# Score matmuls on 64x32 tiles of the array, and whole fp32 weights for the first tiles of a layer

## What was changed

The queries are copied to a plain transposed buffer `qT`, one ScalarE copy of 128 partitions in place of two of 64. One score matmul now covers one head and one window: 64 rows by 32 columns of the array, at tile position (64 * odd, 32 * g), eight positions in turn, even heads into one PSUM bank and odd heads into the other. There are 64 of them for a tile, and the semaphores of both banks rise at the end of all. Both masks are put in the banks first. The buffer of probabilities is laid out by odd and even heads, so the weighted values wait for both halves.

The first 2, 3 and 2 tiles of a layer are projected to keys, queries and values by one fp32 matmul with whole weights and whole x. Rounding of keys and queries stays at the end of the layer before (at the end of the step); the rests are made in steps 0, 2 and 4, two chunks each, the rounding of the values in step 3. VectorE's add of the hidden result comes later in its step and waits for the values' projection too. Memset of `qbd` goes away.

```diff
-    qbd = sb("qbd", [P, PAIRS, 4, 2, WIN])
-    pT = sb("pT", [P, 8, 4, 2, WIN])
+    qT = sb("q_T", [P, PAIRS, P])
+    pT = sb("pT", [P, 2, 4, 4, 2, WIN])
...
+    def whole_weights(a, n):
+        return a.index % (2 * POS) < (2, 3, 2)[n]
+    def new_weights(s, at):
+        layer = (s - at) // (2 * POS)
+        return layer if (s - at) % (2 * POS) == 0 and 0 <= layer < DEPTH else None
...
             def project(a, b, chunk):
+                if whole_weights(a, chunk // 2):
+                    return nc.tensor.matmul(bank(b), tokens((0, P), a.seq, a.pos), weights(chunk), start=True, stop=True)
...
-            def scores(t, half):
-                nc.tensor.matmul(bank(S_BANK + half), ident16[:, :], wide(tile_of(masks, t.pos), 2),
-                                 start=True, stop=False, skip_group_check=True)
-                for quad in (2 * half, 2 * half + 1):
-                    for win in range(WINDOWS):
-                        block_at = (quad % 2) * WINDOWS + (win % 2) * 2 + win // 2
-                        for side in range(2):
-                            h2, rows = 2 * quad + side, 64 * side
-                            last = nc.tensor.matmul(
-                                bank(S_BANK + half)[rows:rows + 64, block_at * KEYS:(block_at + 1) * KEYS],
-                                qbd[:, h2, win].rearrange("p a i -> p (a i)"),
-                                kT[t.seq][:, h2, WIN * win:WIN * win + KEYS],
-                                start=False, stop=(win == WINDOWS - 1), skip_group_check=True,
-                                tile_position=(0, rows))
-                last.then_inc(s_done, 1)
+            def put_mask(t, half):
+                nc.tensor.matmul(bank(S_BANK + half), ident16[:, :], wide(tile_of(masks, t.pos), 2),
+                                 start=True, stop=False, skip_group_check=True)
+            def scores(t):
+                for four in range(2):
+                    for win in range(WINDOWS):
+                        block_at = 4 * four + (win % 2) * 2 + win // 2
+                        for g in range(4):
+                            h2 = 4 * four + g
+                            for odd in range(2):
+                                rows = slice(64 * odd, 64 * odd + 64)
+                                last = nc.tensor.matmul(
+                                    bank(S_BANK + odd)[WIN * g:WIN * g + WIN, block_at * KEYS:(block_at + 1) * KEYS],
+                                    qT[rows, h2, WIN * win:WIN * win + WIN],
+                                    kT[t.seq][rows, h2, WIN * win:WIN * win + KEYS],
+                                    start=False, stop=(win == WINDOWS - 1), skip_group_check=True,
+                                    tile_position=(64 * odd, WIN * g))
+                                if four == 1 and win == WINDOWS - 1 and g == 3:
+                                    last.then_inc(s_done, 1)
...
                 if t.live:
                     pe.wait_ge(tk_out, t.index * 2 + 2)
-                    scores(t, 0)
+                    put_mask(t, 0)
                     pe.wait_ge(tq_out, t.index * 2 + 2)
-                    scores(t, 1)
+                    put_mask(t, 1)
+                    scores(t)
...
             def queries_out(t, j):
                 act.wait_ge(tq_done, t.index * 2 + j + 1)
-                for half in range(2):
-                    rows = slice(64 * half, 64 * half + 64)
-                    last = nc.scalar.activation(
-                        qbd[rows, 4 * j:4 * j + 4, :, half, :],
-                        bank(T_BANKS[1])[rows, :].rearrange("p (h w i) -> p h w i", w=WINDOWS, i=WIN),
-                        ACT.Copy)
-                last.then_inc(tq_out, 1)
+                nc.scalar.activation(qT[:, 4 * j:4 * j + 4, :],
+                                     bank(T_BANKS[1]).rearrange("p (h t) -> p h t", t=P),
+                                     ACT.Copy).then_inc(tq_out, 1)
...
                     keys_out(t, 1)
+                    queries_out(t, 1)
...
-                if t.live:
-                    queries_out(t, 1)
...
+                for n, done in enumerate((k_done, q_done, v_done)):
+                    if new_weights(a.index, 2 * n) is not None:
+                        rest_of_weights(new_weights(a.index, 2 * n), range(2 * n, 2 * n + 2), done)
```

More of the change, by code:

```diff
@@ L242, in _ @@
             nc.gpsimd.tensor_copy(resident["ident16"][:, :], ident[:, :]).then_inc(const_ready, 1)
-            nc.gpsimd.memset(resident["qbd"][:, :, :, :, :], 0.0).then_inc(const_ready, 1)
-            nc.gpsimd.memset(resident["pT"][:, :, :, :, :], 0.0).then_inc(const_ready, 1)
+            nc.gpsimd.memset(resident["pT"][:, :, :, :, :, :], 0.0).then_inc(const_ready, 1)
             pool.wait_ge(resident["small_loaded"], SMALL_LOADED)
@@ L372, in _ @@
                                      scale=gam[:, 0:1], bias=bet[:, 0:1]).then_inc(turned_out, 1)
-            act.wait_ge(const_ready, 8)
+            act.wait_ge(const_ready, 7)
             for j in range(NB):
@@ L582, in phase_two @@
     masks, first, ident16 = (env["resident"][k] for k in ("masks", "first", "ident16"))
-    qbd, pT = env["resident"]["qbd"], env["resident"]["pT"]
+    qT, pT = env["resident"]["qT"], env["resident"]["pT"]
     loads, small_loaded = env["resident"]["loads"], env["resident"]["small_loaded"]
@@ L674, in run @@
         for s in range(-1, TILES + 6):
[L675 to L680, removed]
+            step(Tile(s // 2, s % 2))
+    def whole_weights(a, n):
[3 more added lines that the diff above has]
+        return layer if (s - at) % (2 * POS) == 0 and 0 <= layer < DEPTH else None
     def so_far(a):
@@ L762, in _ @@
             sp.wait_ge(w_split, W_CHUNKS)
+            sp.wait_ge(v_done, 4)
             load_wkq(1)
@@ L773, in start_of_layer @@
                     sp.wait_ge(w_split, (l + 1) * W_CHUNKS)
+                    sp.wait_ge(v_done, (l * 2 * POS + 2) * 2)
                     load_wkq(l + 1)
@@ L832, in normalise, with step @@
                                             ALU.mult).then_inc(hat, 1)
-            def step(a, new_kq=None, round_v=None, split_v=None):
+            def step(a):
                 nxt, m, t = a.lag(-1), a.lag(2), a.lag(3)
@@ L913, in project, with weights_ready @@
                 return nc.tensor.matmul(bank(b), lo, w_hi[:, columns], start=False, stop=True)
+            def weights_ready(a, n):
+                if whole_weights(a, n):
+                    if n < 2:
+                        pe.wait_ge(wkq_in, (a.layer + 1) * 32)
+                    else:
+                        pe.wait_ge(wv_in, (a.layer + 1) * 16)
+                else:
+                    pe.wait_ge(w_split, a.layer * W_CHUNKS + 2 * n + 2)
             def turn(dst, src):
@@ L957, in probabilities, with values, step @@
                 last.then_inc(pt_done, 1)
-            def values(o, half):
-                pe.wait_ge(pt_out, o.index * 2 + half + 1)
-                for h2 in range(4 * half, 4 * half + 4):
+            def values(o):
+                pe.wait_ge(pt_out, o.index * 2 + 2)
+                for h2 in range(PAIRS):
                     for parity, val in enumerate((vs[o.seq], vn[o.seq])):
                         for odd in range(2):
-                            h = 2 * h2 + odd
-                            out = bank(2 + half)[64 * odd:64 * odd + 64, (h2 % 4) * P:(h2 % 4 + 1) * P]
+                            h, i = 2 * h2 + odd, 2 * (h2 // 4) + parity
+                            out = bank(2 + h2 // 4)[64 * odd:64 * odd + 64, (h2 % 4) * P:(h2 % 4 + 1) * P]
                             out = out.rearrange("p (v w i) -> p v w i", w=2, i=WIN)
                             last = nc.tensor.matmul(out[:, :, parity, :], val[:, h * DH:(h + 1) * DH],
-                                                    pT[:, 2 * (h // 4) + parity, h % 4, :, :],
+                                                    pT[:, odd, i, h2 % 4, :, :],
                                                     start=True, stop=True, skip_group_check=True,
                                                     tile_position=(0, 64 * odd))
-                last.then_inc(pv_done, 1)
-            def step(a, new_kq=None, round_v=None, split_v=None):
+                    if h2 % 4 == 3:
+                        last.then_inc(pv_done, 1)
+            def step(a):
                 t, o = a.lag(3), a.lag(4)
@@ L980, in step @@
                     pe.wait_ge(x_split, a.index + 1)
-                    pe.wait_ge(w_split, a.layer * W_CHUNKS + 2)
+                    weights_ready(a, 0)
                     wait(pe, k_squared, a.index * 2)
@@ L999, in project_q @@
                         wait(pe, q_turned, a.index)
-                        pe.wait_ge(w_split, a.layer * W_CHUNKS + 4)
+                        weights_ready(a, 1)
                     project(a, 2 + j, 2 + j).then_inc(q_done, 1)
@@ L1032, in step @@
                     pe.wait_ge(tk_out, t.index * 2 + 2)
```

(35 more changed lines are left out.)

## The program it belongs to

```python
qkv = x @ Wqkv                                # 128 -> 3 * 1024, 16 heads of 64
q = l2norm(q) * qs                            # k likewise; then rotary tables
sim = einsum('bhwie,bhwje->bhwij', bq, bk2) * QK_SCALE   # window of 32 queries, 64 keys
sim = where(mask, -max, sim)
attn = softmax(sim, -1)
out = einsum('bhwij,bhwje->bhwie', attn, bv2)
x = out @ Wo + x
x = ffn(x) + x                                # layer norm, 128 -> 2 * 341, gelu gate, 341 -> 128
```

## Baseline

| | before |
|---|---|
| median of 3 runs | 1879.15 us (1878.95 to 1881.62) |
| the profiled execution | 1874.92 us, its span 1873.1 us |
| PE busy (matmul) | 1684.1 us, 90% of the span |
| PEld busy (weight load) | 1330.5 us, 71% |
| DVE busy | 1533.0 us, 82% |
| ACT busy | 1366.2 us, 73% |
| POOL busy | 1469.5 us, 78% |
| mean granted TensorE clock | 0.965 of full speed |

### Profiler output for the unedited kernel

How to read it: one execution, slowest core, us unless ns; L and a number is a source line. 1 busy time by engine, 2 the same in 40 slices (tenths; PEclk the granted TensorE clock), 3 DMA queues, 4 the chain that set the end, 5 groups by cost and what they waited for, 6 DMA issues and landing times. The chain is left out here.

```text
span 1873.1 us, 47653 instructions
## 1 busy us (share of the span) xinstructions
PE 1684.1 (90%) x18608; PEld 1330.5 (71%) x18608; DVE 1533.0 (82%) x2890; ACT 1366.2 (73%) x2486; POOL 1469.5 (78%) x1497
## 2 busy tenths in 40 slices
PE   6854699999999989999989999989999989999984
PEld 2323577777777877877777778777777777787773
DVE  5986788887888888888888888888888888888854
ACT  4012678877878778788778787887887877878871
POOL 2955888878888878888888888888888878888830
PEclk9975899999999999999999999999999999999996
DMA  5000111111211101311111211111310110211100
GB/s 137 0 1 12 53 43 37 40 29 38 76 49 41 38 27 41 94 32 37 37 41 34 88 41 38 40 28 38 97 38 27 41 38 27 64 38 38 35 27 29
DMA packets 48160, 79.99 MB, mean 43 GB/s; under 512 B 13428, under 2 KB 32258, under 8 KB 47810
## 3 DMA queue, kind: packets, MB, share of 16 engines
q1 hardware_dynamic: 47938, 76.94, 14.2%
HBM read 25.80 MB, written 1.05 MB: 14 GB/s over the span
## 5 line engine op out<-in xcount | busy, mean ns | idle before, releaser
L831 POOL TENSOR_TENSOR kq<-kq,inv 128x512 f32<-128x512 f32 x384 | 395.0, 1050 | 28.7 <-DVE inv L1289 28.7
L1263 DVE TENSOR_TENSOR kq<-PS,turn_tab 128x1024 f32<-128x1024 f32 x192 | 235.0, 1224 | 205.4 <-issue 147.7
L818 POOL TENSOR_TENSOR kq<-kq,kq_sin 128x512 f32<-128x512 f32 x192 | 249.6, 1300 | 92.1 <-DVE kq_sin L1263 87.0
L911 PE MATMUL PS<-w_hi,x_hi 128*128 128x512 f32 x576 | 271.2, 471 | 28.5 <-POOL x_lo L882 20.7
L824 POOL TENSOR_TENSOR sqr<-sqr 128x512 f32<-128x512 f32 x192 | 245.4, 1281 | 37.9 <-ACT sqr L1098 36.6
L819 POOL TENSOR_TENSOR kq<-kq,kq_sin 128x512 f32<-128x512 f32 x192 | 250.1, 1303 | 0.0
L1098 ACT ACTIVATE sqr<-PS 128x512 f32<-128x512 f32 x384 | 207.3, 594 | 56.6 <-DVE kq_sin L1263 56.2
L916 PE MATMUL PS<-ident,kq 128*128 128x128 f32 x1536 | 217.4, 274 | 24.8 <-ACT kT L1109 21.1
L942 PEld LDWEIGHTS PS<-kT,qbd 128*64 128x64 f32 x6144 | 196.8, 139 | 57.4 <-issue 57.4
L916 PEld LDWEIGHTS PS<-ident,kq 128*128 128x128 f32 x1536 | 181.7, 141 | 78.2 <-POOL kq L831 29.5
L1144 ACT ACTIVATE pT<-PS 64x512 f32<-64x512 f32 x384 | 227.0, 591 | 9.0 <-PE PS L916 3.1
(11 more groups left out here) (140 smaller groups left out, 3589.9 us busy)
## 6 DMA issues: line engine op xcount, KB each, us to landing
vs<-vn SPq DMA_DIRECT2D x96, 384.0 KB, 3.8
vs<-vn SPq DMA_DIRECT2D x94, 128.0 KB, 3.6
wkq<-in_Wqkv SPq DMA_DIRECT2D x12, 512.0 KB, 6.1
rope_in<-in_rope SPq DMA_DIRECT2D x48, 128.0 KB, 3.9
w_v<-in_Wqkv SPq DMA_DIRECT2D x6, 512.0 KB, 7.9
w_o<-in_Wo SPq DMA_DIRECT2D x6, 512.0 KB, 5.2
w<-in_W SPq DMA_DIRECT2D x6, 341.0 KB, 5.1
X<-in_x SPq DMA_DIRECT2D x2, 512.0 KB, 5.0
```

The lines of the kernel that those rows point to most:

```text
L818: nc.gpsimd.tensor_tensor(whole[:, :, 0:HALF], whole[:, :, 0:HALF], sines[:, :, HALF:DH], ALU.add)
L831: nc.gpsimd.tensor_tensor(part, part, by.unsqueeze(2).to_broadcast([P, 8, DH]), ALU.mult).then_inc(hat, 1)
L911: nc.tensor.matmul(bank(b), hi, w_hi[:, columns], start=True, stop=False)
L1263: return nc.vector.tensor_tensor(dst, src, wide(turn_tab[a.par][:, n, c, :]), ALU.mult)
```

## On the chip

Run time went down by 3.3%.

| | before | after |
|---|---|---|
| median | 1879.05 us (1876.95 to 1881.62, 4 runs) | 1816.07 us (1813.51 to 1818.99, 4 runs) |
| ratio | | 0.9665, 95% interval 0.9646 to 0.9684 |
| span of the profiled execution | 1873.1 us | 1813.8 us |
| mean granted TensorE clock | 0.965 | 0.968 |

The kernel became 63 us (3.35%) faster. First the page after, its part 1: busy time, share of the span and instructions of each engine.

A forecast was written before the change was run, and what follows sets the result against it. TensorE, busy 90% of the span, was taken to bound the kernel. 1879 - 48 (scores) - 25 (ScalarE waits) + 10 (later maximum, values) - 2 (projections) = 1814 us, put at 1825 us for uncertainty; range 1755 to 1960 us.

The forecast's parts named there:

- TensorE bounds this kernel: Whole kernel: TensorE is busy 90% of the span, so the change is worth its effect on TensorE's own time and waits.
- The scores' own cost: Score matmuls on TensorE: 128 rows at about 13 ns each, 1.7 us a tile in place of 2.2.
- The scores' worth: Score matmuls on TensorE: 0.5 us less a tile on 96 tiles, 48 us saved.
- the waits for ScalarE: TensorE's 27.7 us before masks nearly gone, and part of 21.1 us before transposes, through one query copy: 25 us saved.
- the later maximum and values: VectorE's first maximum starts only after all scores, and weighted values wait for both halves: 10 us charged.
- The projections "about even": First tiles of a layer: 84 whole projections 0.18 us dearer each, 15 us, against 17 us of stalls saved.
- a stall of 2 us each: Layer's start: the stall that whole projections replace, 2 us each and somewhat more in the first layer, 17 us.

## Review

### Why the time came close to the prediction, and the reasons did not

**The main cause.** Of the 63 us, 39 come from taking apart the block in which the weights of the next layer are split: VectorE's subtractions were spread over three steps, and ScalarE's rounding moved to the end of its step. With whole weights in use and the scores as before, but the splitting left in one block, the kernel ran at 0.9952 of the kernel before. With the block taken apart it ran at 0.9743. In the block VectorE worked 5.48 us on four chunks between a tile's softmax and its sums of squares, and ScalarE 2.18 us on their rounding, while GpSimd and TensorE waited for what stood behind. A pair of tiles, measured between the starts of a GpSimd instruction that occurs once in it, ordinarily took 33.3 us before. Each of the five boundaries between layers cost 6.1 to 8.9 us more than the ordinary pairs, 7.5 in the mean. With the block taken apart, a boundary cost between 1.1 and 1.7 us. The three boundaries at which TensorE's clock fell were up to 2.8 us dearer than the two at which it did not (shown below). Which of the two engines' parts counts more was not separated. The whole weights did not remove a wait of their own: by themselves they cost about 5 us (0.9924 to 0.9952; the two intervals overlap). They were needed because the first tiles of a layer must be projected before the spread splitting is done.

**The account in the order in which pieces were added**, each from the ratios to the kernel before, 1% being 18.8 us. Every ratio is uncertain by about 0.2%, so a share is by about 5 us:

| piece | ratio with it | share |
|---|---|---|
| VectorE's add of the hidden result moved | 0.9924 | -14 us |
| whole weights for the first tiles | 0.9952 | +5 us |
| block of splitting taken apart | 0.9743 | -39 us |
| scores on eight positions, one copy of the queries | 0.9665 | -15 us |

The shares depend on this order. With the moved add and then the score part put in first, the scores are worth 23 us, and the whole weights and the spread splitting together 26 us in place of 34.

**"TensorE bounds this kernel", since it is busy 90% of the span.** This is the step that failed. With the score part alone TensorE lost about 65 us of busy time (1684.1 to 1618.8 us) and the kernel took 1878.04 us, ratio 1.0004. The pace of an ordinary pair came from a chain in which the engines take turns. From a tile's scores to the transposes of its probabilities it runs through VectorE's maxima, differences, sums and products, with ScalarE's exponentials and GpSimd's product between them. From those transposes to the next masks it runs through TensorE, which worked 8.7 us there without a wait (923.52 to 932.23 in the timeline before). Time saved in the scores lies in the first of the two stretches, and was spent waiting. Time added there does show once VectorE has to wait for it: with only two positions in turn, 1.72 us more a tile cost 1.5 us, and VectorE's maxima waited 167.0 us for scores over the span. A busy share of 90% does not tell a limit from a close second.

**The scores' own cost.** The forecast was 13 ns for each of the 128 matmul rows of a tile's scores, and 0.5 us less a tile. The 13 ns were a choice between about 9 and 34 ns that no row showed. Measured were 10 ns from one start to the next (11 ns if taken up to the next projection, as the forecast took its 34 ns) and, with the masks, 0.86 us less. So far the size was nearly right. The mechanism was right: when only two positions alternated, the same 128 rows took 3.21 us instead of 1.49, and the kernel 1960.16 us. The Trainium skill, "TensorE: Matmul & The Clock Gate", section "Part 3: Packing small matmuls — row/col tiling", says that matmuls on different tiles of the array overlap, about 4 ns between starts. The overlap is what the trace shows, but a steady stream of weight load and matmul pairs came to 10 ns here. The Trainium skill, "TensorEngine Tiling (Array Packing)", section "Instruction Overhead", has about 60 cycles for each matmul. As an estimate at 2.4 GHz that is 25 ns; counted for each of the 128 rows it makes 3.2 us a tile, and the measured 1.49 us is less than half of that. Counted once for each of the 64 matmuls of the source it makes 1.6 us, near the measured time, so the trace speaks only against the count by rows.

**The scores' worth.** The forecast gave 48 us to the scores and 25 us to the waits for ScalarE, less 10 us for the later maximum and values. Alone, this part gave nothing. Beside the moved add it gave 23 us, in the full change about 15 us. In the second step of a pair the chain to the probabilities' transposes, 8.5 us from the first mask, did not shorten with the scores, because VectorE came to the first maximum 2.35 us after that mask in either kernel. In the first step the maximum now waited for all scores, which made each ordinary pair 0.2 us longer than with the copy alone. That is some 9 us over 48 pairs, an estimate, so the 10 us charged for the later maximum and values were about right. VectorE's waits before its maxima rose from 4.2 to 22.2 us in all. The copy of the queries and its place ahead of the squares gave 17 us in the old kernel (ratio 0.991). That is not far from 25 us, but partly by luck: TensorE's waits of 27.7 us before the masks went, and an ordinary pair became only 0.1 us shorter (33.3 to 33.2 us). Some 10 us of the gain lay at the boundaries, where TensorE's clock no longer fell.

**The projections "about even".** The unit cost was right: a whole projection takes 0.86 us, a split one 0.69 us. The other side was mis-sized: "a stall of 2 us each" against a surcharge of 6.1 to 8.9 us at each of five boundaries, spread over three pairs. The stall was looked for in TensorE's waits for the split weights, where there is hardly any (7.8 us, once, in the first layer). It sat in the engines that do the splitting. Nor did the first layer gain: its 7.8 us went, but TensorE's waits for the split of x there rose from 20.7 to 28.5 us, and the first layer norm came at 254.66 us against 253.87.

**What was not weighed.** The moved add was in the diff and got no term. It alone is worth 14 us and decides whether the faster scores pay.

So the forecast of 1825 us and the measured 1816.07 us lie close by luck: two errors cancelled. The scores and copies were rated at 63 us in place of about 15 (23 in the other order), and the weights part at 2 us in place of 48, of which 14 are the moved add.

### What to carry to other kernels

In a software pipeline over several engines, read the time of one period from a once-per-period instruction and compare periods. Longer ones can point to work that is done in one block, here on VectorE and ScalarE, and it can be worth spreading even when that engine is not the busiest. Before giving a saving on the busiest engine its full worth, measure from a fixed point of the step whether the next result it waits for would come any earlier. An instruction moved within an in-order engine can be worth more than one made faster, and can decide whether another saving counts.

### What the runs showed of the hardware

- Two positions in different row groups of the array (64 rows by 32 columns each) started a row every 24 ns, two in different column groups (128 rows by 64 columns) every 30 ns, and eight every 10 ns. Two against eight is thus far from a factor of four. What limits the eight was not tried.
- In the traces of all four kernels with about 24,700 matmul rows TensorE stops at least once for 1.3 to 3.4 us in the middle of the scores, with nothing to wait for that the profile shows. In the traces of the five kernels with about 18,600 rows there is no such stop. In the trace after, two are longer than 2 us, and one of them, of 2.48 us, made a pair of 36.5 us out of an ordinary one:

```profile
756.70 1.37 PE L962 MATMUL PS<-kT,q_T 64*32 64x64 f32 x115
...
760.55 0.34 PE L962 MATMUL PS<-kT,q_T 64*32 64x64 f32 x13 [2.48 <-issue]
```

Over the whole span such stops before scores come to 6.6 us. The DMA queue that the page of the profile calls instruction moved 3.23 MB in place of 2.46. That the stops are fetches of instructions fits, and was not tested.
- VectorE's rests of the weights (SBUF operands, 128x512) took 1.37 us each in the block and between 0.68 and 1.78 us over the trace before, while its product of the same size from PSUM took 0.69 us. What else was running is a likely reason, not a shown one.
- At a layer boundary TensorE's granted clock could fall to half, and the boundaries at which it did were longer. The busy time of PE, PEld, DVE, ACT and POOL, the clock and the DMA in one stretch, before:

```profile
387.00:425.00 38.00, 32.89 (x379) 26.48 (x378) 32.99 (x57) 29.24 (x54) 30.11 (x30) 0.95 0.12 33
```

And after:

```profile
387.00:425.00 38.00, 35.78 (x527) 27.42 (x528) 33.01 (x61) 31.98 (x60) 33.44 (x35) 1.00 0.15 41
```

A mean of 0.95 says that TensorE ran at 1.2 in place of 2.4 GHz for about a tenth of this stretch. TensorE was idle for 5 us of it, and after for 2 us. Just before the clock fell TensorE was nearly idle: busy 0.28 us of the 2 from 419 to 421. The mean clock was then 0.60 from 421 to 423, 0.50 to 427, and again 1.00 from 429. After, it stayed at 1.00. In the trace before, the clock stayed at 1.00 through the third and fourth boundary, which cost 6.3 and 6.1 us; the three at which it fell cost 8.7, 7.6 and 8.9. So most of the surcharge is there without the slower clock. That the difference of 1.3 to 2.8 us is the clock's doing is likely, and no run held all else fixed.
